# Two long cross attentions: scores of a head pair in one stacked product, key rows spread by DMA, shared values by transpose

**Profiler page.** One profiled execution on the slowest core, in us unless ns is written; L12 is line 12 of the kernel. 1 busy time (PEld: TensorE's weight loads), 2 busy tenths in 40 slices (PEclk: granted clock), 3 DMA queues, 4 the chain that ended last, 5 costly groups with the idle time before them and its releaser, 6 DMA issues.

```text
span 2834.5 us, 47950 instructions
## 1 busy us (share of the span) xinstructions
PE 2496.2 (88%) x19822; PEld 1914.8 (68%) x19822; DVE 1601.3 (56%) x3267; ACT 1158.6 (41%) x1943; POOL 287.2 (10%) x266
## 2 busy tenths in 40 slices
PE   6999999789998877869889999978997999989668
PEld 3788888544555466558677777756996777777435
DVE  6655663253353446457667767645665666666342
ACT  3333333123132322332256666633443666666321
POOL 1221120000000000110221111000003111110000
PEclk9999999899999989979999999987998999999769
DMA  3000100200001011022100100011211010000132
GB/s 121 24 24 24 34 14 30 81 22 30 22 30 51 1 56 45 24 101 93 44 28 25 48 25 25 2 60 60 90 46 47 25 48 25 25 25 2 60 126 97
DMA packets 74638, 124.76 MB, mean 44 GB/s; under 512 B 5652, under 2 KB 56118, under 8 KB 74423
## 3 DMA queue, kind: packets, MB, share of 16 engines
q1 hardware_dynamic: 74424, 121.69, 12.5%
HBM read 121.16 MB, written 0.52 MB: 43 GB/s over the span
## 4 chain that ended last, share of the span: by engine, by line
PE 61%; issue 17%; DVE 11%; ACT 6%; DVEq 2%; POOL 1%; DMA 1%; POOLq 0%; SPq 0%; ACTq 0%
PE ps L870 8%; PE ps L1367 7%; PE ps L1344 5%; PE ps L888 4%; PE ps L813 4%; ACT w L1072 4%; PE ps L855 3%; PE ps L243 2%; PE ps L1756 2%; PE ps L839 2%; PE ps L856 2%; PE ps L251 2%; PE ps L1738 2%; PE ps L366 2%; PE ps L1355 1%
## 5 line engine op out<-in xcount | busy, mean ns | idle before, releaser
L870 PE MATMUL ps<-consts,w 128*128 128x128 f32 (+1 forms) x1664 | 273.7, 278 | 78.1 <-DVE w L1143 40.1
L1135 DVE TENSOR_REDUCE scratch<-ps 128x1 f32<-128x512 f32 (+1 forms) x512 | 262.5, 568 | 47.9 <-PE ps L856 42.3
L870 PEld LDWEIGHTS ps<-consts,w 128*128 128x128 f32 (+1 forms) x1664 | 196.5, 141 | 134.0 <-issue 66.9
L1072 ACT ACTIVATE w<-ps 128x512 f32<-128x512 f32 x256 | 153.0, 598 | 318.4 <-PE ps L870 318.4
L1077 ACT ACTIVATE w<-ps,scratch 128x512 f32<-128x512 f32 (+1 forms) x384 | 255.4, 705 | 12.0 <-DVE scratch L1137 8.9
L1143 DVE COPY w<-ps 128x512 f32<-128x512 f32 (+1 forms) x256 | 125.1, 489 | 234.9 <-PE ps L870 234.4
L366 PE MATMUL ps<-rounded 128*128 128x512 f32 x984 | 237.5, 399 | 17.9 <-DVEq L482 13.7
L366 PEld LDWEIGHTS ps<-rounded 128*128 128x128 f32 x984 | 186.8, 193 | 62.0 <-DVEq L482 13.8
L855 PE MATMUL ps<-rounded,hT_rounded 128*128 128x512 f32 (+1 forms) x512 | 203.0, 397 | 2.9 <-POOL rounded L999 2.4
L1367 PE MATMUL ps<-scratch 128*128 128x256 f32 (+2 forms) x896 | 205.4, 383 | 0.0
L813 PE MATMUL ps<-rounded 128*128 128x512 f32 (+1 forms) x768 | 189.1, 385 | 11.7 <-DVE rounded L1114 11.7
(11 more groups left out here) (367 smaller groups left out, 4244.5 us busy)
## 6 DMA issues: line engine op xcount, KB each, us to landing
scratch<-in_ctxT SPq DMA_DIRECT2D x32, 801.0 KB, 5.6
w<-in_w_l SPq DMA_DIRECT2D x16, 1024.0 KB, 7.8
scratch<-in_ctx SPq DMA_DIRECT2D x24, 512.0 KB, 5.2
w<-in_w_l SPq DMA_DIRECT2D x16, 512.0 KB, 4.5
w<-in_w_l SPq DMA_DIRECT2D x27, 256.0 KB, 2.9
scratch<-in_w_l SPq DMA_DIRECT2D x6, 1024.0 KB, 13.1
w<-in_fc_w SPq DMA_DIRECT2D x8, 512.0 KB, 4.6
w<-in_mproj_w SPq DMA_DIRECT2D x4, 1024.0 KB, 7.9
```

Of the source, the lines that this page charges most:

```text
L870: ins = pe.transpose(ps[0:n, 4, i * P:(i + 1) * P], self.p[J % 2][:, kt * P:kt * P + n], ident)
L1072: act.activation(o, i, ACT.Copy).then_inc(self.pT_act, 1)
L1135: dve.tensor_reduce(part[:, c:c + 1], bank(c, self.WIDTHS[c]), AX.X, ALU.max)
```

**Timings so far.**

- profiled execution, its own time: 2836.55 us
- its span: 2834.5 us
- PE busy: 2496.2 us (88%)
- VectorE, ScalarE, GpSimd busy: 56%, 41%, 10%
- L855, first score pass (PE): 512 products, 203.0 us
- L856, second score pass (PE): 512 products, 172.4 us
- chain that ended last, by engine: PE 61%, issue 17%, DVE 11%, ACT 6%

**Task.**

```python
def _L2_xattn_ref(q, k, v, Wq, Wo):
    N_HEADS = 16
    ...
    Q = _split(q @ Wq.T, N_HEADS)
    K = _split(k @ Wq.T, N_HEADS)
    V = _split(v @ Wq.T, N_HEADS)
    scores = jnp.einsum('bhqd,bhkd->bhqk', Q, K) / jnp.sqrt(jnp.asarray(d_k, Q.dtype))
    attn = jax.nn.softmax(scores, axis=-1)
    out = jnp.einsum('bhqk,bhkd->bhqd', attn, V)
    ...
    return out @ Wo.T
def _L3_xattn_ref(query, key, value, Wq, bq, Wk, bk, Wv, bv, Wo, bo):
    ...
    Q = _split_heads(query @ Wq.T + bq)
    K = _split_heads(key @ Wk.T + bk)
    V = _split_heads(value @ Wv.T + bv)
    ...
x = x + _L2_xattn_ref(_layernorm(x, axis=-1), ctx_1024, ctx_1024, L2_xattn_Wq, L2_xattn_Wo)
...
x = x + _L3_xattn_ref(_layernorm(x, axis=-1), ctx_1024, ctx_1024, L3_xattn_Wq, L3_xattn_bq, ...)
```

**Patch.** The key slices are no longer split into `stacks` directly. ScalarE (with shared values GpSimd, from ScalarE's copy `kept`) writes the high part of a slice to `high`, VectorE the low part to `low`. SyncE then issues twelve DMA copies of 32 partitions each, which put the parts of head pair i into the partition blocks high, low, high of `rows[i]`, and GpSimd casts the four row tiles (96 partitions) into `stacks`. The queries are spread in the same way, in twelve small copies for each half sample (blocks high, high and low), and masked by GpSimd. A score is then one pass over 96 partitions. With shared values, the values are PE transposes of the unrounded keys (`kept`) and not products of `stacks`. Slices start one unit earlier (`slots`), the context is loaded in four pieces, slices with separate values are 402, 400, 400 and 400 keys wide, values are made between scores and the second turn, and the product with the values is divided in two.

```diff
             def slots(self, b, j):
-                k = (b, 1, j) if j < 4 else (b + 1, 0, j - 4)
+                k = (b, 1, j + 1) if j < 3 else (b + 1, 0, j - 3) if j < 7 else (b + 1, 1, 0)
...
             def pe_v(self, pe, b, i, into):
                 if self.shared:
-                    pe.wait_ge(self.k_lo, 8 * self.U(b) + i + 1)
...
-                        for quad in range(2):
-                            ins = pe.matmul(ps[0:n, into, a * P + quad * 64:a * P + quad * 64 + 64],
-                                            self.stacks[:, 2 * m + quad, kt * P:kt * P + n], self.halves,
-                                            start=True, stop=True)
+                        ins = pe.transpose(ps[0:n, into, a * P:(a + 1) * P], self.kept[i % 2][:, a * P:a * P + n], ident)
...
             def pe_scores(self, pe, b, j, which):
...
-                    pe.matmul(bank(c, w), self.q_all[:, quad, at:at + 2 * S], keys, start=True, stop=False)
-                    pe.matmul(bank(c, w), self.q_low[:, quad, at:at + 2 * S], keys, start=False, stop=True)\
-                        .then_inc(self.s_psum, 1)
+                    if j % 4 == 0:
+                        pe.wait_ge(self.k_stacked, self.K(b, m, self.slice_of(a + w - 1)) + 1)
+                        pe.wait_ge(self.q_blocks, 2 * self.U(b) + m + 1)
+                    pe.matmul(bank(c, w), self.q_all[0:self.ROWS, j, :], self.stacks[0:self.ROWS, j, a:a + w],
+                              start=True, stop=True).then_inc(self.s_psum, 1)
...
+            def sp_stack(self, sp, b, m, c):
+                w = self.cuts[c][1]
+                n = self.K(b, m, c)
+                if n:
+                    sp.wait_ge(self.k_stacked, n)
+                sp.wait_ge(self.k_hi, n + 1)
+                for block in (0, 2):
+                    for i in range(4):
+                        sp.dma_start(self.rows[i][32 * block:32 * block + 32, 0:w],
+                                     own(self.high[n % 2])[32 * i:32 * i + 32, 0:w]).then_inc(self.k_moved, 16)
+                sp.wait_ge(self.k_lo, n + 1)
+                for i in range(4):
+                    sp.dma_start(self.rows[i][32:64, 0:w], own(self.low[n % 2])[32 * i:32 * i + 32, 0:w])\
+                        .then_inc(self.k_moved, 16)
+
+            def sp_q(self, sp, b, m):
+                group = 2 * self.U(b) + m
+                if group:
+                    sp.wait_ge(self.q_blocks, group)
...
+                for i in range(4):
+                    for block, part in enumerate(("hi", "hi", "lo")):
+                        sp.dma_start(self.q_rows[32 * block:32 * block + 32, i, :],
+                                     own(self.q[part])[32 * i:32 * i + 32, m, b * S:(b + 1) * S])\
+                            .then_inc(self.q_moved, 16)
...
+            def pool_high(self, pool, b, m, c):
+                if not self.shared:
+                    return
...
+                pool.wait_ge(self.k_kept, n + 1)
+                if n >= 2:
+                    pool.wait_ge(self.k_moved, self.MOVED * (n - 1))
+                pool.tensor_copy(self.high[n % 2][:, 0:w], self.kept[n % 2][:, 0:w]).then_inc(self.k_hi, 1)
+
+            def pool_stack(self, pool, b, m, c):
...
+                pool.wait_ge(self.k_moved, self.MOVED * (n + 1))
+                for i in range(4):
+                    ins = pool.tensor_copy(self.stacks[0:self.ROWS, 4 * m + i, a:a + w],
+                                           self.rows[i][0:self.ROWS, 0:w])
+                ins.then_inc(self.k_stacked, 1)
...
             def act_k(self, act, b, m, c, at):
...
+                if self.shared:
+                    if n >= 2:
+                        act.wait_ge(self.v_psum, n - 1)
+                    act.activation(self.kept[n % 2][:, 0:w], bank(at, w), ACT.Copy).then_inc(self.k_kept, 1)
+                    return
+                if n:
+                    act.wait_ge(self.k_moved, self.MOVED * n)
+                act.activation(self.high[n % 2][:, 0:w], bank(at, w), ACT.Identity, bias=cols[:, self.bk(m)])\
+                    .then_inc(self.k_hi, 1)
...
             def dve_k(self, dve, b, m, c, at):
...
+                dve.wait_ge(self.k_hi, n + 1)
+                if n:
+                    dve.wait_ge(self.k_moved, self.MOVED * n)
```

More of the change, by code:

```diff
@@ L755, in __init__ @@
+                self.loaded = (ctx_even, ctx_odd)
                 self.s_psum, self.max_ready, self.exp_done, self.pT_psum, self.pT_act, self.pT_dve = UNIT
                 W = self.WIDE
+                widths = (CHUNK, CHUNK, CHUNK, W - 3 * CHUNK) if shared else (402, 400, 400, 400)
+                self.cuts = [(sum(widths[:c]), w) for c, w in enumerate(widths)]
+                wide = widths[0]
                 self.VG = HG * self.VH + (HD - 1 if shared else 0)
                 self.VW = 2 * self.VG
-                nw = K2 if shared else 2 * K2
+                nw, nv = (1, 1) if shared else (2, 2)
@@ L770, in __init__ @@
-                self.xT = {"hi": xhi, "lo": xlo}
+                xlo, xhi, self.stacks, qhi, qlo, whi = carve(
+                    (K2, W), (K2, W), (H // 2, W), (K2, N), (K2, N), (nw * K2, D), memory=cross_rounded, ends=ends)
+                assert ends[0] <= CROSS_ROUNDED
+                *self.v, self.st, self.rden, self.q_rows, self.more = carve(
+                    *[(KT * self.VW + HD,)] * nv, (64,), (2 * S,), (4, S), (5 * CHUNK if shared else wide,),
+                    start=ends[0])
@@ L771, in __init__ @@
+                self.ctx = carve((K2, W))[0]
+                self.x = {"hi": xhi, "lo": xlo}
                 self.q = {"hi": qhi, "lo": qlo}
-                self.w = {"hi": whi, "lo": wlo}
-                self.v = carve((KT * self.VW + HD,), (KT * self.VW + HD,), start=ROUNDED_AT + ends[0])
+                at = slot * 4 * K2 * D + K2 * D
+                self.w = {"hi": whi, "lo": wp_rounded[:, at:at + nw * K2 * D].rearrange("p (k n) -> p k n", n=D)}
+                self.q_all = hT_rounded[:, :].rearrange("p (j q) -> p j q", j=H // 2)
@@ L778, in __init__ @@
                                        for g in range(K2)])
-                flat = "p a b -> p (a b)"
-                self.p = [w1[i].rearrange(flat)[:, 0:KEYS] for i in range(2)]
-                self.pT = [w2[i].rearrange(flat)[:, 0:KT * P].rearrange("p (t r) -> p t r", t=KT) for i in range(2)]
                 self.oT = hn[:, :, :].rearrange("p t d -> p (t d)").rearrange("p (k n) -> p k n", k=K2)
                 spare = x0[:, :, :].rearrange("p t d -> p (t d)")
-                self.acc = spare[:, 0:8 * S]
-                self.rden = spare[:, 8 * S:10 * S]
+                self.acc, spare = spare[:, 0:8 * S], spare[:, 8 * S:16 * S]
+                turned = 2 * KEYS
+                parts = turned + 2 * KT * P
+                self.p = [w_all[:, i * KEYS:(i + 1) * KEYS] for i in range(2)]
+                self.pT = [w_all[:, turned + i * KT * P:turned + (i + 1) * KT * P]
+                           .rearrange("p (t r) -> p t r", t=KT) for i in range(2)]
+                piece = lambda memory, i, at=0: memory[:, at + i * wide:at + (i + 1) * wide]
+                if shared:
+                    self.high, self.low = ([piece(w_all_rounded, i, parts) for i in range(2)],
+                                           [piece(w_all_rounded, 2, parts)] * 2)
+                    self.rows = [piece(self.more, i) for i in range(4)]
+                    self.kept = [spare, piece(self.more, 4)]
+                else:
+                    self.high, self.low = ([piece(w_all_rounded, i, parts)] * 2 for i in range(2))
+                    self.rows = [piece(w_all, 2, parts), piece(w_all, 3, parts), piece(spare, 0), self.more]
             def U(self, b):
@@ L792, in J, with span, slice_of, K @@
                 return UNITS_OF_FIRST + self.nj * self.U(b) + j
-            def span(self, c, kind):
+            def span(self, c):
                 w = self.WIDTHS[c]
-                return c * CHUNK, (w + 1 if kind == "k" and c == 3 else w)
+                return c * CHUNK, w + 1 if c == 3 else w
+            def slice_of(self, key):
+                return [c for c, (a, w) in enumerate(self.cuts) if key >= a][-1]
             def slots(self, b, j):
-                k = (b, 1, j) if j < 4 else (b + 1, 0, j - 4)
+                k = (b, 1, j + 1) if j < 3 else (b + 1, 0, j - 3) if j < 7 else (b + 1, 1, 0)
                 if self.shared:
-                    return k, [(b, (3, 4, 5, 6, 7)[j]) if j < 5 else (b + 1, j - 5)]
-                v = ([(b, 5), (b, 6)], [], [], [(b + 1, 0)], [(b + 1, 1)], [(b + 1, 2)], [(b + 1, 3)], [(b + 1, 4)])[j]
-                return k, v
+                    return k, [(b, j + 3) if j < 5 else (b + 1, j - 5)]
+                return k, [(b, 6)] if not j else [] if j == 1 else [(b + 1, j - 2)]
+            def K(self, b, m, c):
+                return 8 * self.U(b) + 4 * m + c
             def pe_k(self, pe, b, m, c, into):
-                a, w = self.span(c, "k")
```

(256 more changed lines are left out.)

115 lines of the change are left out of this document (47 added, 68 removed).

**After the run.** The edit cost 25.7% of the run time.

The changed kernel takes 3561.6 us (median of four runs, 3556.31 to 3565.62) against 2832.2 us before: a ratio of 1.257, 95% interval 1.254 to 1.259. It is 729 us slower. The profiled execution took 3562.03 us, its span is 3560.1 us.

What follows compares the result with a forecast made beforehand. TensorE's order of work was taken as the bound before; slice periods of 9.2 and 8.9 us against 6.88 and 7.25 cost 64 x 2.3 + 64 x 1.65, about 250 us. Forecast 3075 us, range 2890 to 3200.

Steps and rivals of the forecast that it cites:

- What the change gives: Head pairs on TensorE: dropping the second score pass and filling PE's waits alone might give 0.8 to 1.3 us a pair.
- The chain: Once per key slice, single row buffers: twelve issues, last landing and four casts in sequence, 9.0 us on average with shared values.
- the landing: Key slice copies: 1.9 us estimated for 64 KB, against 2.9 us after issue for the smallest regular load.
- the four casts: Key slice casts into stacks: 0.61 us per 512 columns, 2.4 us for four, or 2.0 at 400 columns.
- The step that failed: SyncE's issue of one copy: 0.37 us with the gap, between 0.28 and 0.40, so 4.5 us for twelve.
- 9.0 without them: Shared-value slice period before query copies: 9.5 us for a full slice, 7 for the 66-column one, 9.0 on average.
- Its second half: Query copies on SyncE, 24 per sample: claimed to add some 0.3 us to the slice period.
- 9.5 and 8.6: Slice periods before query copies: about 9.5 us for a full shared slice, 8.6 with separate values.
- 2833 plus 250: Whole kernel: periods of 9.2 and 8.9 us against 6.88 and 7.25 cost about 250 us over 64 pairs per stage.
- The strongest other side: SyncE issues at 0.1 us, chain under 6 us, about 2730 us in all; chance of faster by over 0.3%: 0.11.

**Why the prediction was right in its direction and wrong in its size.**

The main cause of the measured outcome is SyncE's issue of the small copies, 0.62 us each, in a chain that lets hardly anything overlap. With the copies left out behind the first of each stage, and all else of the change kept, the kernel took 2717.6 us; with them it takes 3561.6. So copies and their waits cost 844 us, and the rest of the change gives 118 us back against the kernel before.

*What the change gives.* The forecast was 0.8 to 1.3 us a head pair, some 120 us. That held: 118 us without the copies, with shared pairs at 5.5 to 6.0 us in place of 6.88. How much of it comes from the single pass, from the transposes and from the new order, no run separates.

*The chain.* The forecast said that a key slice (a quarter of the keys for half of a sample's heads) needs twelve issues, a landing and four casts one after the other, since the row buffers are single, and that there is one slice per pair. The trace after shows just that, and these terms were near: the landing was put at 1.9 us and took 2.1, the four casts at 2.4 us and took 2.28.

*The step that failed: 0.37 us for one issue.* It took 0.62. I had taken it between a DMA of few rows (0.28 us) and one of a pair of large loads (0.40 us), both from DRAM; neither row had an SBUF source. In bursts of twelve behind the end of the kernel before, one issue took 0.63 to 0.68 us from SBUF, for 8 to 128 rows and 64 to 512 columns alike, and 0.46 to 0.48 us from DRAM (32 and 128 rows of 512 columns). So of the 0.25 us that were missing, these bursts put about 0.17 down to the SBUF source; the rest is that from DRAM, too, a burst took 0.46 and not 0.37. The trace of the kernel before held nearer rows than the two chosen: nine loads from DRAM in a row, eight of them of 64 KB, with issues of 0.38 us for the first and 0.47 to 0.60 us behind it. Four of them:

```profile
2676.27 0.38 SPq L2337 DMA_DIRECT2D scratch<-in_Wd  x1
...
2678.43 0.59 SPq L2337 DMA_DIRECT2D scratch<-in_Wd  x1
2679.06 0.47 SPq L2337 DMA_DIRECT2D scratch<-in_Wi  x1
...
2680.73 0.60 SPq L2341 DMA_DIRECT2D scratch<-in_scan_small  x1
```

Twelve times 0.25 us is 3.0 us a slice. With the query copies left out, a sample of the shared stage took 96.9 us, 12.1 a slice, where the forecast had 9.0 without them: that term nearly by itself.

*Its second half: query copies at 0.3 us a slice.* Twenty-four issues a sample at 0.37 us are 1.1 us a slice, so 0.3 takes most of them as hidden in SyncE's waits, and the forecast gives no reason for it. But twelve issues are 7.5 us, more than the wait of about 4 us that they fall into; without them the kernel took 3430.2 us, so they cost 131 us, 1.0 us for each of 128 slices, 0.7 more than forecast.

Together the two make 3.7 us a slice. SyncE's queue in the changed kernel shows it, from a burst of query copies (L1043) to the same burst of the next sample, first in the shared stage, then with separate values:

```profile
1590.27 7.96 SPq L1043 DMA_DIRECT2D scratch<-cross_rounded  x12
...
1641.70 8.32 SPq L1043 DMA_DIRECT2D scratch<-cross_rounded  x12
...
1694.44 7.47 SPq L1043 DMA_DIRECT2D scratch<-cross_rounded  x12
...
2725.28 7.47 SPq L1043 DMA_DIRECT2D scratch<-cross_rounded  x12
...
2826.47 7.47 SPq L1043 DMA_DIRECT2D scratch<-cross_rounded  x12
```

That is 104.2 us for eight slices, 13.0 each, where 9.2 was forecast; with separate values a sample took 101.2 us, 12.6 a slice, where 8.9 was forecast. The miss is 3.7 to 3.8 us a slice; 128 slices make some 480 us, and the measured time lies 487 us above the forecast. That they agree this closely is in part chance, as smaller misses cancel. The forecast's own terms add up to 9.4 and 8.4 us where it says 9.5 and 8.6; it counts the last issue beside a landing that runs from the start of that issue; it has no term for the context loads, 2.1 us a sample; and 2833 plus 250 is 3083, not 3075.

Of those 104.2 us SyncE issues for 80.4 (120 copies of keys and queries, most at 0.62 us and some single ones longer, and four context loads); the other 24 it waits for landings and for GpSimd. The issues alone are more than the 55 us that a sample of eight pairs took before: even with every landing and cast overlapped, the shared stage would by this count still be slower than before.

*The strongest other side.* The forecast named one way to a faster kernel: an issue of 0.1 us, a chain that then fits into the pairs, and 2730 us. No run had such an issue. An estimate from the sample above: 120 copies at 0.1 us in place of 0.62 take 62 us off the 104.2 and leave 5.2 us a slice, under the 5.5 to 6.0 us of the pairs without copies, which went with 2718 us. So the rival failed by its condition, the cost of an issue. And it is the count that costs, not the bytes: with a slice's bytes in four copies of 96 rows in place of twelve of 32, an issue still took 0.62 us and the kernel 3011.4 us, 550 us less.

The Trainium skill, page "DMA: Bandwidth & Descriptors", section "Anatomy of one DMA — SWDGE (gpsimd) path", gives a DMA a fixed cost of about 2.0 us, most of it completion; it is fitted on another issuing engine, but the 2.1 us of landing here agree. The Trainium skill, page "Trainium Kernel Development and Optimization", section "Key Constraints", says that issuing from several engines "only saves the sequencer's issue time"; here that time is 80.4 of 104.2 us. No run here moved issues to another engine, nor gave the row tiles a second buffer, so what either would win back is not shown.

**What to carry to other kernels.**

Price a stage that spreads rows by DMA by the count of its copies times the issue time of one, taken from a burst with the same kind of source, and compare that with the period it must fit into: here 120 copies and four loads, 80.4 us of issues, for a sample that had taken about 55 us. Then follow the buffers: where the next issue waits for the consumer of the last, issue, landing and consumer add up and do not overlap. A trade that takes a pass off a busy engine is only as good as the idle queue that it gives the work to.

**What the runs showed that was not expected.**

- In bursts of twelve copies of the same shape, the source changed the issue time on SyncE: 0.63 us from SBUF against 0.46 from DRAM for 32 rows of 512 columns. Rows and columns hardly mattered: 0.64 us for 128 rows, 0.68 for 8 rows, 0.63 for 64 columns. The source is not all that matters: single loads from DRAM late in the kernel before took 0.47 to 0.60 us, and why they differ was not tested.
- PE's granted clock in the shared stage fell from 0.98 to a mean of 0.72 of full speed, between its two levels (1.2 and 2.4 GHz), where PE was busy for 58% of the stage in place of 89%; PE's transposes went from 278 to 327 ns on average. Without the copies the granted clock was 0.97 and they took 276 ns. In the slow kernel PE is off the chain that ended last (from 1600 to 1720 us it holds nothing of PE), so the lower clock cost nothing there that shows.
